# Flamingo cross-attention block: the head projection of two batches at once, in three fp32r terms, with two transposes back

### What is the reference?

```python
# x, ctx: (32, 128, 128) fp32; 16 heads of 64, INNER = 1024
def attn(q, k, v):
    dots = einsum('bhid,bhjd->bhij', q @ Wq, k @ Wk) * 64**-0.5   # split in 16 heads
    attn = softmax(causal_and_key_mask(dots))
    out = einsum('bhij,bhjd->bhid', attn, v @ Wv)                 # (32, 128, 1024)
    return out @ Wo + bo                                          # the head projection
x = x + tanh(g_xattn) * attn(layernorm(x), ctx, ctx)
h = gelu(layernorm(x) @ Wfc_q.T + b_fc + 2 * lora)                # 128 -> 512, fake-quantised W
x = x + tanh(g_ffn) * (h @ Wproj_q.T + b_proj + 2 * lora)         # 512 -> 128
```

### Which lines change?

Heads are kept for a pair as a hi part (copied by ScalarE, fp32r) and a lo part (the difference, by VectorE). One projection per pair computes the output transposed, output dims on partitions and 256 positions as columns, in three fp32r terms for each of 8 chunks. VectorE copies the result to SBUF, two TensorE transposes turn it back, and VectorE adds both batches to X at once. The projection stands in odd slots; in even slots two jobs stand in its place. Wo is split once. In the last slots the same functions are called.

```diff
-        headT = sb("headT", [P, FEATS * P])
+        headT_hi = sb("headT_hi", [P, FEATS, 2 * P], F32R)
+        headT_lo = sb("headT_lo", [P, FEATS, 2 * P], F32R)
+        yT = sb("yT", [P, 2 * P])
...
         Wo_sb = sb("Wo_sb", [P, FEATS, P])
+        Wo_hi = sb("Wo_hi", [P, FEATS, P], F32R)
+        Wo_lo = sb("Wo_lo", [P, FEATS, P], F32R)
...
+            def head_hi_copy(i, c, o):
+                act.wait_ge(heads_done, 2 * (4 * i + c) + o + 1)
+                if c >= 2:
+                    act.wait_ge(yT_done, 2 * i + c // 2)
+                act.activation(headT_hi[:, 4 * o:4 * o + 4, c % 2 * P:c % 2 * P + P],
+                               O[o][:, :].rearrange("p (j t) -> p j t", j=4), ACT.Copy)\
+                    .then_inc(head_hi, 1)
...
@@ -358,8 +370,15 @@
 
             def slot(i, c, filler=None):
                 jobs = pair_there(i, c, 1)
+                if there(i, c - 2) and c % 2 == 1:
+                    head_hi_copy(i, c - 2, 0)
+                    head_hi_copy(i, c - 2, 1)
                 if there(i, c - 1):
                     exps(i, c - 1, 3)
+                if there(i, c - 2) and c % 2 == 0:
+                    head_hi_copy(i, c - 2, 0)
+                    head_hi_copy(i, c - 2, 1)
+                if there(i, c - 1):
                     probT_copy(i, c - 1, 0)
...
-            def headT_copy(i, c, o):
-                dve.wait_ge(heads_done, 2 * (4 * i + c) + o + 1)
-                if c >= 1:
-                    dve.wait_ge(y_done, 4 * i + c)
-                dve.tensor_copy(headT[:, 512 * o:512 * o + 512], O[o][:, :]).then_inc(headT_done, 1)
-
-            def add_y(i, c):
-                dve.wait_ge(y_done, 4 * i + c + 1)
-                dve.wait_ge(resid_done, 2 * i + c // 2 + 1)
-                xb = X[:, bass.ds((4 * i + c) * P, P)]
-                dve.tensor_tensor(xb, O0[:, 0:P], xb, ALU.add).then_inc(x_done, 1)
+            def head_lo_copy(i, c, o):
+                dve.wait_ge(head_hi, 2 * (4 * i + c) + o + 1)
+                if c >= 2:
+                    dve.wait_ge(yT_done, 2 * i + c // 2)
+                cut = (slice(None), slice(4 * o, 4 * o + 4), slice(c % 2 * P, c % 2 * P + P))
+                dve.tensor_tensor(headT_lo[cut], O[o][:, :].rearrange("p (j t) -> p j t", j=4),
+                                  headT_hi[cut].bitcast(F32), ALU.subtract).then_inc(head_lo, 1)
+
+            def yT_copy(i, p):
+                dve.wait_ge(yT_done, 2 * i + p + 1)
+                if p >= 1:
+                    dve.wait_ge(y_done, 2 * i + p)
+                dve.tensor_copy(yT[:, :], O0[:, 0:2 * P]).then_inc(yT_out, 1)
+
+            def add_y(i, p):
+                dve.wait_ge(y_done, 2 * i + p + 1)
+                dve.wait_ge(resid_done, 2 * i + p + 1)
+                xp = X[:, bass.ds((4 * i + 2 * p) * P, 2 * P)]
+                dve.tensor_tensor(xp, O0[:, 2 * P:4 * P], xp, ALU.add).then_inc(x_done, 2)
...
-                if there(i, c - 2):
-                    headT_copy(i, c - 2, 0)
-                    headT_copy(i, c - 2, 1)
+                odd, pair = c % 2 == 1, c // 2 - 1
+                if there(i, c - 2) and odd:
+                    head_lo_copy(i, c - 2, 0)
+                    head_lo_copy(i, c - 2, 1)
                 if there(i, c):
                     mask_max(i, c, 0)
                     if first:
@@ -545,6 +575,9 @@
                     first_v_copy(0)
                 if there(i, c - 1):
                     inverse(i, c - 1, 3)
+                if there(i, c - 2) and not odd:
+                    head_lo_copy(i, c - 2, 0)
+                    head_lo_copy(i, c - 2, 1)
                 if there(i, c - 1):
                     probT_copy(i, c - 1, 1)
                 if there(i, c):
@@ -554,14 +587,16 @@
                     batch_bias(i, c + 1)
                 if first:
                     first_v_copy(2)
+                if there(i, c - 2) and odd:
+                    yT_copy(i, pair)
                 if there(i, c):
...
-                if there(i, c - 2):
-                    add_y(i, c - 2)
                 if there(i, c - 1):
                     probT_copy(i, c - 1, 3)
+                if there(i, c - 2) and odd:
+                    add_y(i, pair)
...
-                dve.tensor_scalar(Wo_sb[:, :, :], Wo_sb[:, :, :], gates[:, 0:1], None, ALU.mult)\
+                dve.tensor_scalar(Wo_hi[:, :, :], Wo_sb[:, :, :], gates[:, 0:1], None, ALU.mult)\
                     .then_inc(wo_ready, 1)
+                dve.wait_ge(wo_ready, 1)
+                dve.scalar_tensor_tensor(out=Wo_lo[:, :, :], in0=Wo_sb[:, :, :], scalar=gates[:, 0:1],
+                                         in1=Wo_hi[:, :, :].bitcast(F32), op0=ALU.mult,
+                                         op1=ALU.subtract).then_inc(wo_ready, 1)
...
-                    pe.wait_ge(headT_done, 2 * b)
-                    pe.wait_ge(x_done, b)
+                    pe.wait_ge(head_lo, 2 * b)
+                if not (isinstance(i, int) and b < 2):
+                    pe.wait_ge(x_done, b - c % 2)
...
-            def project(i, c, part=range(FEATS)):
-                b = 4 * i + c
-                pe.wait_ge(headT_done, 2 * b + 2)
-                if isinstance(i, int) and b == 0:
-                    pe.wait_ge(wo_ready, 1)
-                for j in part:
-                    m = pe.matmul(O0[:, 0:P], headT[:, j * P:j * P + P], Wo_sb[:, j, :],
-                                  start=(j == 0), stop=(j == FEATS - 1))
-                if FEATS - 1 in part:
-                    m.then_inc(y_done, 1)
+            def project(i, p):
+
+                pe.wait_ge(head_lo, 4 * (2 * i + p) + 4)
+                if isinstance(i, int) and 2 * i + p == 0:
+                    pe.wait_ge(wo_ready, 2)
+                for j in range(FEATS):
+                    w, m = (Wo_hi, Wo_hi, Wo_lo), (headT_hi, headT_lo, headT_hi)
+                    for n in range(3):
+                        y = pe.matmul(O0[:, 0:2 * P], w[n][:, j, :], m[n][:, j, :],
+                                      start=(j == 0 and n == 0), stop=(j == FEATS - 1 and n == 2))
+                y.then_inc(yT_done, 1)
+
+            def turn_y(i, p):
+                pe.wait_ge(yT_out, 2 * i + p + 1)
+                for r in range(2):
+                    t = pe.transpose(O0[:, (2 + r) * P:(3 + r) * P], yT[:, r * P:r * P + P], ident[:, :])
+                t.then_inc(y_done, 1)
...
-                early = 2 if isinstance(i, int) and 4 * i + c == 1 else 0
+
+                projects = c % 2 == 1 and there(i, c - 2)
+                early = 2 if jobs and not projects and there(i, c - 1) else 0
                 for n in range(early):
                     job(i, c, n)
-                if there(i, c - 2) and jobs:
-                    project(i, c - 2)
                 if filler:
-                    pe.wait_ge(headT_done, 2 * (4 * i + c - 2) + 2)
+                    pe.wait_ge(head_lo, 2 * (4 * i + c - 2) + 2)
                     filler()
-                if there(i, c - 2) and not jobs:
-                    project(i, c - 2, range(FEATS // 2) if there(i, c - 1) else range(FEATS))
+                if projects:
+                    project(i, c // 2 - 1)
                 if there(i, c - 1):
                     turn_probs(i, c - 1, 2)
                     turn_probs(i, c - 1, 3)
-                    if not jobs:
-                        project(i, c - 2, range(FEATS // 2, FEATS))
+                if projects and there(i, c - 1):
+                    turn_y(i, c // 2 - 1)
                 if jobs:
                     for n in range(early, len(JOBS)):
                         job(i, c, n)
...
+            turn_y(LOOPS, (BATCHES - LAST) // 2 - 1)
```

More of the change, by code:

```diff
@@ L136, in build @@
         (scores_done, masked_done, exp_done, inv_done, prob_done, turned_done, probT_act, probT_dve,
-         heads_done, headT_done, y_done, x_done, bias_done, turn_done, thi_done, tlo_done, qk_done,
+         heads_done, head_hi, head_lo, yT_done, yT_out, y_done, x_done, bias_done, turn_done, thi_done, tlo_done, qk_done,
          qk_out, v_done, v_out, ln_stats, ln_rstd, ln_done, resid_done) = (sem(n) for n in (
              "scores_done", "masked_done", "exp_done", "inv_done", "prob_done", "turned_done",
-             "probT_act", "probT_dve", "heads_done", "headT_done", "y_done", "x_done", "bias_done",
+             "probT_act", "probT_dve", "heads_done", "head_hi", "head_lo", "yT_done", "yT_out", "y_done", "x_done", "bias_done",
              "turn_done", "thi_done", "tlo_done", "qk_done", "qk_out", "v_done", "v_out",
@@ L433, in _ @@
             for c in range(GROUPS):
+                if c == 1:
+                    slot(LOOPS, BATCHES + 1 - LAST)
                 for f in range(CHUNKS):
```

### Where does the old version spend its time?

How to read it: one execution, slowest core, us unless ns; L and a number is a source line. 1 busy time by engine, 2 the same in 40 slices (tenths; PEclk the granted TensorE clock), 3 DMA queues, 4 the chain that set the end, 5 groups by cost and what they waited for, 6 DMA issues and landing times.

```text
span 463.6 us, 13744 instructions
## 1 busy us (share of the span) xinstructions
PE 448.9 (97%) x4519; PEld 416.1 (90%) x4519; DVE 349.7 (75%) x1682; ACT 335.5 (72%) x1281; POOL 179.4 (39%) x189
## 2 busy tenths in 40 slices
PE   8779999999999999999999999999999998899997
PEld 8678999999999999999998999889999998789897
DVE  4868787878787878787878898977879879545541
ACT  4568777777777878787877777677777778655432
POOL 3254444434343434343425343333335445413310
PEclk9989999999999999999999999999999999999999
DMA  6910000000000000000000000000000000001012
GB/s 207 267 46 13 1 14 4 11 0 11 0 11 0 11 0 11 0 11 0 11 3 1 13 2 13 1 14 1 1 2 2 2 1 3 1 1 46 24 47 68
DMA packets 14987, 10.21 MB, mean 22 GB/s; under 512 B 2176, under 2 KB 13072, under 8 KB 14944
## 3 DMA queue, kind: packets, MB, share of 16 engines
q1 hardware_dynamic: 13712, 8.48, 6.4%
q10 hardware_dynamic: 1232, 1.18, 0.8%
HBM read 7.56 MB, written 2.10 MB: 21 GB/s over the span
## 4 chain that ended last, share of the span: by engine, by line
PE 90%; DVE 2%; ACT 1%; issue 0%; DVEq 0%
PE A L841 14%; PE T L853 13%; PE O L883 12%; PE O L871 12%; PE A L779 10%; PE A L781 10%; PE A L780 10%; PE T L1053 6%; PE A L788 1%; PE O L1023 1%; ACT prob L337 1%; DVE v L474 1%; DVE probT L513 0%; DVE wabs L629 0%; DVE Wt L650 0%
## 5 line engine op out<-in xcount | busy, mean ns | idle before, releaser
L243 POOL TENSOR_TENSOR prob<-prob,invsum 128x512 f32<-128x512 f32 x128 | 133.6, 1048 | 227.3 <-DVE invsum L507 227.2
L337 ACT ACTIVATE prob<-prob,rowmin 128x128 f32<-128x128 f32 x512 | 198.1, 393 | 0.0
L499 DVE CUSTOM_DVE_ANT_0 prob<-A,bias 128x128 f32<-128x128 f32 x512 | 112.9, 286 | 17.4 <-PE A L841 13.7
L337 ACT ACTIVATION_READ_ACCUMULATOR prob<-prob,rowmin 128x1 f32 x512 | 99.0, 193 | 0.0
L346 ACT ACTIVATE probT<-T 128x512 f32<-128x512 f32 x64 | 37.7, 589 | 82.5 <-PE T L853 82.5
L841 PE MATMUL A<-qk 64*128 64x128 f32 x1024 | 67.6, 283 | 6.1 <-DVE v L474 3.5
L841 PEld LDWEIGHTS A<-qk 64*128 64x128 f32 x1024 | 61.3, 191 | 12.0 <-issue 12.0
L853 PE MATMUL T<-ident,prob 128*128 128x128 f32 x512 | 68.5, 277 | 0.0
L871 PE MATMUL O<-probT,v 128*64 128x128 f32 x1024 | 63.0, 276 | 3.3 <-DVE probT L513 3.3
L331 ACT ACTIVATE qk<-A 128x512 f32<-128x512 f32 x120 | 64.8, 587 | 1.8 <-PE A L781 1.1
L871 PEld LDWEIGHTS O<-probT,v 128*64 128x64 f32 x1024 | 55.3, 137 | 11.6 <-issue 11.6
(11 more groups left out here) (175 smaller groups left out, 742.3 us busy)
## 6 DMA issues: line engine op xcount, KB each, us to landing
C<-in_ctx SPq DMA_DIRECT2D x16, 128.0 KB, 2.1
out<-X SPq DMA_DIRECT2D x7, 256.0 KB, 2.3
Wo_sb<-in_L_xattn_Wo SPq DMA_DIRECT2D x1, 512.0 KB, 10.6
maskb<-in_mask_BxS_bf SPq DMA_DIRECT2D x1, 448.0 KB, 11.5
prob<-in_L_xattn_Wk SPq DMA_DIRECT2D x1, 256.0 KB, 3.7
prob<-in_L_xattn_Wk ACTq DMA_DIRECT2D x1, 256.0 KB, 4.2
prob<-in_L_xattn_Wq SPq DMA_DIRECT2D x1, 256.0 KB, 5.9
prob<-in_L_xattn_Wq ACTq DMA_DIRECT2D x1, 256.0 KB, 6.1
```

Source lines behind the costliest of these rows:

```text
L243: pool.tensor_tensor(pr, pr, invsum[:, c % 2, 4 * g:4 * g + 4].unsqueeze(2) .to_broadcast([P, 4, P]), ALU.mult).then_inc(prob_done, 1)
L337: e = act.activation(prob[:, c % 2, h, :], prob[:, c % 2, h, :], ACT.Exp, bias=rowmin[:, c % 2, h:h + 1], scale=-1.0, accum_out=rowsum[:, ...
L499: m = dve.tensor_tensor_reduce(prob[:, c % 2, h, :], A[g][:, n * P:n * P + P], bias[:, c % 2, :], 1.0, FMAX, ALU.add, ALU.min, rowmin[:, c ...
```

### How fast was the old version?

| | |
|---|---|
| time, median of 3 runs | 465.65 us (465.26 to 466.68) |
| the profiled execution: its time / its span | 465.45 us / 463.6 us |
| granted TensorE clock, mean | 0.996 |
| busy: PE, PEld, DVE | 448.9 us (97%), 416.1 us (90%), 349.7 us (75%) |
| busy: ACT, POOL | 335.5 us (72%), 179.4 us (39%) |
| chain that ended last | PE 90%, DVE 2%, ACT 1%, of which the projection L883 12% |
| longest idle of ACT | before probT L346, 82.5 us over all, ended by PE T L853 |

### What did the forecast say?

TensorE was taken to bound the kernel (90% of the chain of waits). Odd slots grow 1.25 us, even slots gain 0.85: 0.4 us per pair, 5.5 over some 14 pairs; 465.65 + 5.5 = 471, range 467.0 to 475.0.

### What happened to the run time?

Change in run time: +1.9%.

The changed kernel takes 475.16 us (median of 4 runs, 474.03 to 476.47) against 466.16 us; ratio 1.0189, 95% interval 1.0145 to 1.0233. It is slower by about 9 us. The profiled execution has a span of 474.7 us against 463.6 us.

A forecast was written before the change was run, and what follows sets the result against it.

The forecast's parts named there:

- The main cause, as forecast: Steady slots: all projection moves to odd slots, even slots lose work that covered VectorE; a pair gets 0.4 us longer.
- TensorE's own gain: Per pair on TensorE alone: 3.58 us removed, 2.8 for matmuls and 0.25 for transposes added; gain about 0.5 us.
- The odd slots were forecast to grow by 1.25 us: Odd slots, now holding all of the projection: 2.8 + 0.25 - 1.79 = 1.25 us longer.
- The stall at the third job: Even slots: TensorE reaches the job after 5.2 us, VectorE has read A2 at about 6.0; stall about 0.8 us.
- The even slot was to gain 0.85 us: Even slots: 1.79 us of TensorE work removed, less 0.95 us of stalls at two jobs.
- The terms behind the 6.0: VectorE after the scores: 1.38 us to start, mask groups 1.70, reciprocal, head remainders 1.36, probT copy 0.68, mask group 2 0.85.
- ScalarE's added copies: ScalarE: 1.2 us more per batch fits into idle time of over 2 us per slot; charged nothing.
- the split of Wo and the slots without jobs change little: Outside the steady pairs: little change expected, no time added to the forecast.
- the 5.5 forecast: Steady part: 0.4 us longer per pair over some 14 steady pairs, 5.5 us.

### Why was the prediction right?

The time was forecast at 471.0 us, within 467 to 475, slower; it is 475.16 us against 466.16, ratio 1.0189 (1.0145 to 1.0233). On the 465.65 us from which the forecast started that is 474.4, near the upper end of the range. Direction and mechanism held; of 9.0 us slower only 5.4 were forecast, and the step that missed is named below.

- **The main cause, as forecast.** A slot is the time from the scores of one batch to those of the next. TensorE bounded the kernel. The change puts the whole projection of a pair into the odd slots and leaves the even slots with less TensorE work than the other engines need to empty the PSUM banks. In slots 2 to 17 an odd slot went from 12.18 to 13.34 us, an even one only from 11.76 to 10.93, though 1.79 us of TensorE work had left it. A pair of slots became 0.39 us longer. With the same placement but the old plain fp32 matmuls, and no added copies on ScalarE, the even slots took 10.92 to 11.01 us too, the odd ones 13.93, and the kernel 483.43 us: the placement costs 1.0 us per pair, and the cheaper matmuls give back 0.6 of it.
- **TensorE's own gain, forecast at 0.5 us per pair.** It is real, and 0.6 us: 24 fp32r matmuls took 2.82 us and the two transposes 0.14, against 3.58. The odd slots were forecast to grow by 1.25 us and grew by 1.16 to 1.2.
- **The stall at the third job.** Its start was forecast from VectorE's order of work at about 6.0 us after the scores; it starts at 5.92. The even slot was to gain 0.85 us and gained 0.8. The terms behind the 6.0 add up to 6.1, as they are durations and VectorE's instructions overlap a little: from start to start the two head remainders take 1.18 us and not 1.36, and VectorE has read the third job's bank 5.8 us after the scores. About half of the stall comes earlier than forecast, at the last four transposes, which start 0.4 us late because they wait for VectorE's copy of probT. What was not seen is that ScalarE's copies of the Q and K results stand at almost the same place: with VectorE's masks put first the third job started at 5.10, but the fifth waited 0.72 us for ScalarE and the slot stayed at 10.93 us. With ScalarE's first two copies early as well the slot took 10.52 us, and with the last copies of both engines early 10.12, and a pair 23.66 us, below the 23.90 of the kernel before. The Trainium skill, "TensorE: Matmul & The Clock Gate", section "Architectural detail: the array is 16× 32×32, not 1× 128×128", says that VectorE and ScalarE take their queues in strict order; these runs agree, as the order of their copies alone moved the slot from 10.93 to 10.12 us.
- **ScalarE's added copies.** They were charged nothing, and that held: without them the even slots were no shorter, and with them ScalarE's first Q and K copies start 6.83 us after the scores, as before the change. They only took idle time, 1.46 us left of 2.42.
- **The step that missed: "the split of Wo and the slots without jobs change little".** The steady part, slots 2 to 27, lost 4.4 us in the profiles (3.15 + 1.22), near the 5.5 forecast. The ends lost the rest. Slot 1, in which VectorE spends 1.94 us on the low part of Wo, grew by 0.33 us; with the placement alone, which doesn't split Wo, it grew by 0.05. Slot 30, which has no jobs, lost its projection and gained nothing: the head remainders, between the mask groups, came into VectorE's chain to the last copy of probT, TensorE waited 3.35 us instead of 1.16, and its granted clock fell to the lower level, so that the attention matmuls behind took 3.40 us instead of 1.97. The slot went from 8.98 to 11.01 us. With the heads copied at its start it took 8.99 us at full clock, and the kernel 473.08 us. Behind slot 30, slots 31 to 33, the projection of the last pair and the feed-forward part took 1.67 us more, almost all of it (1.65) before the first matmul of the feed-forward part: the last projection, of two batches at once, starts at 420.44, and the feed-forward part at 424.25, behind the transposes that bring the result back. Together these ends are 0.33 us in slot 1, 2.31 in slots 28 to 30 (1.43 of it the half clock) and 1.67 behind, 4.3 us.
- **The clock.** That it falls to half after TensorE has waited was in no term of the sum. The Trainium skill, "TensorE: Matmul & The Clock Gate", section "What's actually happening", has the clock gated by how busy the engine has been; the profiles agree in slot 30, where the half clock came in five profiles with waits of about 3.35 us together, and not with 2.73 or with 1.16. The waits alone don't decide it, though. In slot 0 the profile of the change has such a stretch too (13.58 us instead of 12.27), and of the six other profiles two have it and four don't, with waits of 2.4 to 2.6 us ahead of the slot in all seven. And the kernel before itself ran at a mean granted clock from 0.993 to 1.0, with spans from 466.5 down to 461.1 us. The three other executions of the changed kernel ran at 0.992 and 0.993, like most of the kernel before, so how much of the 9.0 us between the medians is the half clock of slot 30 stays open. The stretch in slot 0 (1.3 us), and the later start of the first scores (1.11 us, not there in other profiles with the same lead-in), come and go between executions. Of the 11.1 us between the two profiled spans some 2.4 are of this kind.

Open: whether the 1.67 us behind slot 30 would go with another order was not tried. Open is also why the kernel with the last copies of both engines early was no faster as a whole, 472.22 us, than the one with only ScalarE's first two copies and VectorE's masks early, 471.79 us, though its loop is 2.1 us shorter. Its profile has the lower clock over twice the time around slot 30 and a mean of 0.985, which is a reason that the profile shows, not one that was isolated.

### What carries over to other kernels?

Work of the bounding engine is not only cost: it also covers the time in which others empty its buffers. Before such work is moved from one stage to another, add up for the stage that it leaves what every other engine must still do before the next write into each buffer, in the order of its queue, and take the longest, not the first one found; behind one wall there was a second here at almost the same place. Then look at the stages without the usual fill, at the start and the end, one by one: a few slots out of 34 held almost half of the loss that belongs to the change (4.3 us, 1.4 of it half clock, against 4.4 in the steady part).

### What did the runs show of the hardware?

- In five profiles TensorE waited about 3.35 us in pieces of 0.34, 1.08 and 1.93 us within one slot of 11 us, and its clock dropped to the lower level, in two of them already during the last wait; no single wait was longer than 1.93 us. With pieces of 0.34, 0.34 and 2.05 us it did not, in one profile. Between the scores and the attention matmuls there were 5.7 us with nothing but 16 transposes and these waits, and 5.1 us in the profile in which the clock held; which of the two the clock answered to was not separated. At the lower level the 32 attention matmuls took 3.40 instead of 1.97 us.
- The same waits did not always have the same effect: ahead of slot 0 TensorE waited 2.4 to 2.6 us in all seven profiles, and the clock fell there in three of them.
- Eight fp32 projections of 128 columns, 16 instructions on TensorE, take 1.79 us; the 24 fp32r matmuls of 256 columns that do the same for two batches take 2.82 us. Three terms of fp32r are thus about 0.8 us cheaper per pair of batches than the plain fp32 matmuls (3.58 us), before the transposes and the split.
- The same kernel, the one before, ran with mean granted clocks of 0.993, 0.996 and 1.0 in different executions, and spans of 464.6 to 466.5, about 463.5 and 461.1 us: 1% between the ends of it.
